# One expert tile of a mixture-of-experts stage is run inside the routing of the last attention batch

**Profiler page.** How to read it: one execution, slowest core, us unless ns; L and a number is a source line. 1 busy time by engine, 2 the same in 40 slices (tenths; PEclk the granted TensorE clock), 3 DMA queues, 4 the chain that set the end, 5 groups by cost and what they waited for, 6 DMA issues and landing times. The chain is left out here.

```text
span 737.0 us, 15391 instructions
## 1 busy us (share of the span) xinstructions
PE 708.6 (96%) x4496; PEld 621.7 (84%) x4496; DVE 611.5 (83%) x1519; ACT 448.0 (61%) x781; POOL 255.4 (35%) x228
## 2 busy tenths in 40 slices
PE   8999999999999999999999958999999999999994
PEld 6888888888888888888888836989999999999993
DVE  6776987996988887879878874989989999999992
ACT  4544436445555446455364516888979888898971
POOL 2321313322323323223133421545453545444541
PEclk9999999999999999999999969999999999999997
DMA  5411113203104103112120137676877777686700
GB/s 193 144 58 58 36 51 114 87 2 144 57 0 143 57 5 140 57 57 97 46 114 1 58 94 267 183 268 192 282 217 257 224 254 230 239 260 195 241 23 1
DMA packets 33990, 94.85 MB, mean 129 GB/s; under 512 B 8987, under 2 KB 14365, under 8 KB 31904
## 3 DMA queue, kind: packets, MB, share of 16 engines
q1 hardware_dynamic: 28064, 81.76, 33.3%
q0 software_dynamic: 5888, 12.67, 5.4%
HBM read 85.44 MB, written 14.48 MB: 136 GB/s over the span
## 5 line engine op out<-in xcount | busy, mean ns | idle before, releaser
L1341 PE MATMUL ps_pv<-v_hl,pt_hi 128*128 128x512 f32 x256 | 93.3, 398 | 0.7 <-DVE pt_lo L964 0.7
L556 POOL DMA_INDIRECT row_sb<-rows,tok x44 | 49.2, 1119 | 119.2 <-DVE xn L1262 114.9
L669 ACT ACTIVATE probs<-ps_s,neg_max 128x1536 f32<-128x1536 f32 x32 | 49.5, 1546 | 67.4 <-DVE neg_max L959 67.4
L494 POOL TENSOR_TENSOR v_hl<-v_raw,v_hl 128x1024 fp32r<-128x1024 f32 x18 | 43.1, 2395 | 124.1 <-ACT v_hl L639 124.1
L1333 PE MATMUL ps_s<-xt_hi,k_hi 128*128 128x256 f32 x276 | 78.8, 285 | 1.7 <-DVE xt_lo L1252 1.7
L1293 DVE TENSOR_TENSOR v_hl<-x_both,v_hl 128x512 fp32r<-128x512 f32 x92 | 63.4, 689 | 18.6 <-ACT v_hl L823 18.6
L1334 PE MATMUL ps_s<-xt_lo,k_hi 128*128 128x256 f32 x276 | 78.6, 285 | 0.0
L1335 PE MATMUL ps_s<-xt_hi,k_lo 128*128 128x256 f32 x276 | 78.6, 285 | 0.0
L814 ACT ACTIVATE x_both<-ps_s,vec 128x256 f32<-128x256 f32 x138 | 57.5, 468 | 33.3 <-PE ps_s L1335 33.3
L677 ACT ACTIVATE pt_hi<-ps_a 128x512 fp32r<-128x512 f32 x63 | 37.5, 596 | 57.1 <-PE ps_a L1417 56.7
L572 POOL DMA_INDIRECT out<-vn_f,tok_out x46 | 58.6, 1274 | 38.8 <-DVE vn_f L1275 20.8
(11 more groups left out here) (261 smaller groups left out, 2189.2 us busy)
## 6 DMA issues: line engine op xcount, KB each, us to landing
x<-in_keys_src SPq DMA_DIRECT2D x22, 512.0 KB, 5.1
k_raw<-in_keys_src SPq DMA_DIRECT2D x22, 512.0 KB, 5.4
v_raw<-in_vals_src SPq DMA_DIRECT2D x22, 512.0 KB, 7.2
k_raw<-in_keys_src SPq DMA_DIRECT2D x9, 1024.0 KB, 4.9
v_raw<-in_vals_src SPq DMA_DIRECT2D x9, 1024.0 KB, 4.9
rows<-row_sb SPq DMA_DIRECT2D x7, 1032.0 KB, 4.4
h_sb<-in_vals_src SPq DMA_DIRECT2D x11, 512.0 KB, 6.5
probs<-in_vals_src SPq DMA_DIRECT2D x11, 512.0 KB, 7.7
```

Of the source, the lines that this page charges most:

```text
L494: pool.tensor_tensor(*args, ALU.subtract).then_inc(ctx_lo_ok, 1)
L669: act.activation(probs[:], ps_s[:].rearrange("p a n -> p (a n)"), ACT.Exp, bias=neg_max[:, 0:1], scale=SCALE, accum_out=sums[:, par, t:t + ...
L1341: return pe.matmul(bank[:], ahi, b_hl.rearrange("p n d -> p (n d)"), start=first, stop=last)
```

**Old kernel.**

| | before |
|---|---|
| median of 3 runs | 738.69 us |
| profiled execution, its own time | 738.72 us |
| its span in the trace | 737.0 us |
| TensorE (PE) busy | 708.6 us, 96% |
| VectorE (DVE) busy | 611.5 us, 83% |
| ScalarE (ACT) busy | 448.0 us, 61% |
| GpSimd (POOL) busy | 255.4 us, 35% |

**Computes.**

```
x = x + attention(layernorm(x), ctx)      # 8 batches of 512 tokens, width 256, 1024 context keys + the 512 own
# then, per token, on h = layernorm(x):
aff    = h @ centroids.T ; assign = argmax(aff)              # one of 8 experts
xn     = layernorm(h) * ln_g[e] + ln_b[e]
y      = h + relu(xn @ w1[e].T + b1[e]) @ w2[e].T + b2[e]    # 256 -> 1024 -> 256
out    = x + sigmoid(aff[e]) * y + (1 - sigmoid(aff[e])) * h
```

**Change tried.** Tile 0 is no longer the first tile of expert 0. It is the first 256 tokens, among batches 0 to 4, of the expert that has most of them. Its expert is found on VectorE during batch 6 (`first_expert`), its weights are loaded as the "keys" and "values" of batch 8, its rows are gathered and turned during batch 7, and its first matmul is dealt out in pieces between the routing steps of batch 7. The second matmul follows the last table. The `meta` of tiles 2 and on is made after that; tile 1 always belongs to expert 0, so its weights are loaded without waiting for `meta`. The number of tiles stays 23. The idle matmuls on ones are gone. The buffers of tile 0 are a free value buffer (`g_first`) and `b2_first`; PSUM banks of the last routing are moved.

```diff
 # VectorE
+            def first_expert():
...
+                dve.wait_ge(seen_step, 1)
+                link(dve.max(seen_top[:], seen[:]))
+                link(dve.max_index(seen_i[:], seen_top[:], seen[:]))
+                link(dve.tensor_copy(meta_a[:, 0, 0:1], seen_i[:, 0:1]))
+                dve.tensor_scalar(meta_a[:, 1, 0:1], meta_a[:, 0, 0:1], float(RANKS), None, ALU.mult)
+                link(dve.tensor_scalar(used[:], iota_e[:, 0], meta_a[:, 0, 0:1], None, ALU.is_equal))
+                link(dve.tensor_scalar(meta_a[:, 1, 1:2], used[:, 0:1], float(HALVES), None, ALU.mult))
+                dve.tensor_copy(meta[:, :, 0:2], meta_a[:]).then_inc(meta_ok, 1)
+                dve.tensor_scalar(col_0[:], meta_a[:, 1, 1:2], -float(HALVES), None, ALU.add)
+                link(dve.tensor_tensor(used_step[:, 0:E - 1], used[:, 1:], used[:, 0:E - 1], ALU.subtract))
+                link(dve.tensor_scalar(used_step[:, 0:E - 1], used_step[:, 0:E - 1], float(HALVES), float(RANKS),
+                                       ALU.mult, ALU.add))
...
+                    if is_first_b(b) and t == 3:
+                        read_seen()
...
+                if is_first_b(b):
+                    first_expert()
                 if is_last(b):
+                    expert_x(0, 0)
                     gates(b - 1)
...
-            add_table(LAST - 1)
...
+            for n in range(FC // 2):
+                hidden_lo(0, n)
+            residual(0, 0, 0)
+            residual(0, 0, 1)
+            # (the chain of 12 small operations for meta of tiles 2 and on, ends with meta_ok)
+            w1_rest(1, 1, 0)
+            w1_rest(1, 1, 1)
+            expert_x(1, 1)
+            store_tile(0, 0, 0)
 # ScalarE
                     p_hi(b, t - 1, 2, ps_a)
+                    if is_last(b) and t == 3:
+                        expert_x(0, 0)
                     exps(b, par, t)
...
             turned_h_last(2)
+            hidden(0, 0, 0)
             ln(2, LAST)
...
             normalised(LAST)
+            hidden_hi(0, 0)
+            for n in range(1, FC // 2):
+                hidden(0, 0, n)
+                hidden_hi(0, n)
+            w1_part(1, 1, 0)
+            w1_part(1, 1, 1)
+            expert_x(1, 1)
 # TensorE
+                    if is_last(b) and t == 3:
+                        turn_rows(0, 0)
...
             turn_last_h(0)
             turn_last_h(1)
-            fill_table(LAST - 1)
+            first_matmul(0, 0, range(0, 2))
             pe.wait_ge(ht_ok, DC * LAST + DC)
             affinities(LAST, first_tiles)
+            first_matmul(0, 0, range(2, 3))
             turn_last_h(2)
+            first_matmul(0, 0, range(3, 4))
             pe.wait_ge(ht_ok, DC * LAST + DC + 1)
             affinities(LAST, last_tile)
+            first_matmul(0, 0, range(4, 6))
             rank(LAST)
+            fill_table(LAST - 1)
...
+            first_matmul(0, 0, range(6, 8))
             fill_table(LAST)
-            idle_matmuls(20)
-            turn_rows(0, 0)
-            idle_matmuls(3)
+            second_matmul(0, 0)
+            turn_rows(1, 1)
 # SyncE
+                if is_first_b(b):
+                    sp.wait_ge(meta_ok, 1)
+                    e = expert(0)
+                    load_k(b + 2, e + B)
+                    load_v(b + 2, e + B)
...
+                if is_last(b):
+                    # vec and b2 of tile 0
+                    second_w1(0)
...
+            second_w1(1)          # after the last rows are stored
+            second_w2(0)
+            second_w2(1)
 # GpSimd, at the start of the last batch
+                    pool.tensor_copy(tok[0][:], table[:, bass.ds(col, HALVES)]).then_inc(tok_ok, 1)
+                    for k in range(HALVES):
+                        gather(0, 0, k)
```

More of the change, by code:

```diff
@@ L35 @@
 MAXT = TOKENS // TILE
-META = TILES + 2
+META = TILES
+FIRST_B = B - 2
 GATE, REST = D, D + 4
@@ L193, in xattn_experts @@
         cnt = sb("cnt", [P, E])
-        over = sb("over", [P, E, MAXT])
+        over = ht[:, 0, 0:E * MAXT].rearrange("p (e m) -> p e m", e=E)
         tl = sb("tl", [P, E])
+        seen = sb("seen", [P, E])
+        seen_top = sb("seen_top", [P, E])
+        seen_i = sb("seen_i", [P, E], U32)
+        used = sb("used", [P, E])
+        used_step = sb("used_step", [P, E])
+        col_0 = sb("col_0", [P, 1])
+        meta_a = sb("meta_a", [P, 2, 2])
+        step_col = sb("step_col", [P, E])
         tl1 = sb("tl1", [P, E])
@@ L225, in xattn_experts, with rows_of, b2_of @@
         h1 = x_both
+        def rows_of(j, par):
+            return g_first if isinstance(j, int) and j == 0 else g[par]
+        def b2_of(j, par):
+            return b2_first if isinstance(j, int) and j == 0 else b2_all[par]
         o_sb = vn_f
-        ps_rank, ps_cnt = ps_ma[:, 0:QT * E], ps_mb[:, 0:E]
+        ps_cnt, ps_cnt_last = ps_mb[:, 0:E], ps_b[:, QT * E:QT * E + E]
         LAST = B - 1
@@ L240, in aff_bank, with rank_bank @@
                 return ps_ma[:, 0:QT * E]
-            return ps_s[:, 2, 0:QT * E] if tiles == first_tiles else ps_s[:, 1, DC * P:DC * P + QT * E]
+            return (ps_ma if tiles == first_tiles else ps_mb)[:, 0:QT * E]
         def table_bank(b):
-            return (ps_s[:, 0] if isinstance(b, int) and b == LAST - 1 else ps_ma)[:, 0:E * RANKS]
+            return (ps_mb if isinstance(b, int) and b >= LAST - 1 else ps_ma)[:, 0:E * RANKS]
+        def rank_bank(b):
+            return (ps_b if is_last(b) else ps_ma)[:, 0:QT * E]
         w_in = [sem(f"w{n}_in") for n in range(3)]
@@ L297, in batches, with is_first_b, before_last @@
             body(0, 0)
-            with eng.Fori(0, (B - 2) // 2) as i:
+            with eng.Fori(0, (B - 4) // 2) as i:
                 body(2 * i + 1, 1)
                 body(2 * i + 2, 0)
-            body(LAST, LAST % 2)
+            for b in range(B - 3, B):
+                body(b, b % 2)
+        def is_first_b(b):
+            return isinstance(b, int) and b == FIRST_B
+        def before_last(b):
+            return isinstance(b, int) and b == LAST - 1
         def tiles(eng, body):
-            body(0, 0)
             with eng.Fori(0, (TILES - 3) // 2) as i:
@@ L383, in body, with second_w1, second_w2, expert @@
                     load_x(b + 1, 1 - par)
-                if not is_last(b):
+                if is_first_b(b):
[3 more added lines that the diff above has]
+                    load_v(b + 2, e + B)
+                elif not is_last(b):
                     load_k(b + 2)
                     load_v(b + 2)
+                if is_last(b):
+                    e = expert(0)
+                    sp.wait_ge(pv_done, QT * LAST)
+                    sp.dma_start(vec[0][:], vecs[bass.ds(e, 1)].rearrange("o p n -> (o p) n")).then_inc(vec_in[0], 16)
+                    sp.dma_start(b2_first, b2[bass.ds(e, 1)].broadcast_to([P, D])).then_inc(vec_in[0], 16)
+                    sp.wait_ge(row_ok, LAST)
+                    second_w1(0)
                 if not isinstance(b, int) or b > 0:
                     store_rows(b - 1)
+            def second_w1(n):
+                sp.dma_start(w1_raw[1][n], keys_src[B, n * P:(n + 1) * P]).then_inc(w1_in[1], 16)
+            def second_w2(n):
+                c = slice(n * FC // 2, (n + 1) * FC // 2)
+                sp.dma_start(w2_raw[1][n], vals_src[B].rearrange("(p c) d -> p c d", p=P)[:, c]).then_inc(w2_in[1], 16)
+            def expert(j):
+                settle(sp, settled)
+                return sp.value_load(meta[0:1, 0, bass.ds(j, 1)], min_val=0, max_val=E - 1)
             batches(sp, body)
@@ L397, in _ @@
             sp.dma_start(last_rows[:, :, 0:REST], row_sb[:, :, 0:REST]).then_inc(rows_out, 16)
-            def expert(j):
-                settle(sp, settled)
-                return sp.value_load(meta[0:1, 0, bass.ds(j, 1)], min_val=0, max_val=E - 1)
+            second_w1(1)
+            sp.wait_ge(p_turned, KB * QT * B)
+            second_w2(0)
+            second_w2(1)
             def load_w(j, par):
@@ L429, in load_vec @@
                     sp.wait_ge(h1_ok, FC * (j - 1))
-                e = expert(j) if not isinstance(j, int) or j > 0 else 0
+                e = expert(j) if not isinstance(j, int) or j > 1 else 0
                 sp.dma_start(vec[par][:], vecs[bass.ds(e, 1)].rearrange("o p n -> (o p) n")).then_inc(vec_in[par], 16)
@@ L434, in _ @@
             sp.wait_ge(aff_ps, B + 1)
[L435 to L438, removed]
             load_vec(1, 1)
-            sp.wait_ge(row_ok, B + 1)
-            sp.wait_ge(norm_ok, QT * B)
-            load_w(1, 1)
+            sp.wait_ge(meta_ok, 2)
             sp.wait_ge(ctx_hi_ok, NPIECE * (B + 1))
@@ L447, in tile_body @@
             def tile_body(j, par):
[L448 to L452, removed]
+                if exists(j + 1):
+                    load_vec(j + 1, 1 - par)
+                if exists(j + 2):
+                    load_w(j + 2, par)
             tiles(sp, tile_body)
@@ L501, in body @@
```

(262 more changed lines are left out.)

71 lines of the change are left out of this document (31 added, 40 removed).

**Predicted.** TensorE was taken to bound both stages, but small VectorE steps, the gather and the row split the 24 us between them. Sum: 738.7 - 13 + 2 + 0.8 + 1 = 729.5 us, range 726 to 734 us.

**Outcome.** Change in run time: -1.2%.

| | before | after |
|---|---|---|
| median (4 runs each, same chip) | 738.54 us | 730.49 us |
| lowest to highest | 737.71 to 738.98 us | 728.49 to 731.38 us |
| profiled execution: own time, span | 738.72, 737.0 us | 729.61, 727.9 us |
| PE, DVE busy | 708.6, 611.5 us | 701.9, 616.0 us |

The ratio after to before is 0.9884, 95% interval 0.9854 to 0.9914: the kernel is faster by 1.2%, 8.05 us in the medians and 9.1 us in the spans of the two traces.

What follows compares the result with a forecast made beforehand.

Steps and rivals of the forecast that it cites:

- How much earlier tile 1 starts: At the hand-over between the stages: tile 1 starts at 447 us instead of 460.1 us, 13 us saved.
- settled tile: In the second stage: a tile's usual time, 11.9 us, the distance of two row turns (684.64 and 696.53 us).
- The start of tile 1 after: At the hand-over: 447 us, as VectorE has tile 0's low parts, residuals, tile table and two weight pieces ahead of its split.
- Finding the fullest expert in batch 6: Batch 6: about ten small VectorE steps, 2 us, ahead of xt_lo, with hardly any slack before the projection; nearly 2 us lost.
- Batch 7: In batch 7, four turns and the split of tile 0 cost 0.8 us.
- Pieces ahead of the affinities: In the routing: pieces of tile 0's first matmul ahead of the affinities hold it up by about 1 us.
- The second stage, taken as unchanged: Second stage, 23 tiles: the sum has no term for a gain or loss after tile 1's start.
- The way to the slower side: Hand-over: TensorE stays at low clock, tile 1 starts near 458 us, time 740 us; slower by over 0.2% given 0.04.
- The 96 matmuls: Hand-over, in the slower case: tile 0's 96 matmuls take the gap's length again.

**Why the prediction came out right, and which of its steps did not.**

The prediction said 729.5 us with a range of 726 to 734 us; measured were 730.49 us against 738.54 us before. The main cause of the gain is that TensorE's work for one tile of 256 tokens (tile 0), its first matmul above all, was moved into the gap between the last attention matmul and the next tile's, in which TensorE had mostly waited for small VectorE steps, a gather and a split. With that tile's first matmul (48 matmuls) put back behind the routing and all the rest of the change kept, the kernel took 736.81 us, 0.9986 of the time before with 1 inside the interval; in its trace the next tile started 7.4 us later than in the changed kernel, 1.6 us of it by a half clock in the last attention block of that execution and 5.8 us by the order; 2.7 of the 10.1 us by which that tile had come earlier were still there. With only the early loading of the next tile's weights added to the old kernel, it took 738.55 us, no gain.

- **How much earlier tile 1 starts, delays ahead of it left out: 13 us foreseen, 14.9 us measured.** The prediction let tile 1 start before the change at 460.1 us, when the low part of its weights was done. It started at 461.30 us, directly behind the last matmul of tile 0. Tile 0's place was 16.15 us long instead of the 11.9 us of a settled tile, because part of it ran at the half clock and its second matmul waited for the hidden values. The late weights had a part in that (ScalarE waited for them until 450.29 us): with them loaded early in the old kernel, the place was 13.3 us.
- **The start of tile 1 after.** The prediction put it at 447 us plus 3.8 us of delays, 450.8 us; it was 451.21 us. The reason given (VectorE has the table of tiles and the weight pieces ahead of the split of the rows) was not what held it, though only just: VectorE stood idle for 0.24 us before the split. TensorE's own second matmul ran until the row turn at 448.03 us, and turn, scale on ScalarE and split on VectorE took the 3.18 us to 451.21 us. From the last table to the first matmul it was 11.54 us (439.67 to 451.21) with the tile's work in it, and 10.29 us before (434.86 to 445.15) without: 1.25 us more.
- **Finding the fullest expert in batch 6: 2 us foreseen, 1.4 us measured.** The small steps did stand ahead of the split that the projection waits for. The projection started 1.61 us behind the last matmul ahead of it (364.14 to 365.75 us) instead of 0.24 us (363.88 to 364.12); 1.21 us of that stand in the trace as idle time.
- **Batch 7: 0.8 us foreseen, 3.5 us measured. This is the step that failed.** The prediction priced tile 0's turns and split and nothing else. The turns cost 0.4 us. What it left out was a collision of VectorE with GpSimd. GpSimd issues the tile's gathers ahead of its first split of the batch, so that split came later, and a variance step of VectorE waited for it for 2.98 us instead of 1.92 us; and VectorE reached the update of the token numbers 0.22 us after another split had started (417.84 and 417.62 us), not 0.40 us ahead of it as before (414.09 and 414.49 us), so that it took 2.21 us instead of 0.17 us. This slip of 0.62 us is as long as tile 0's own split, which stands some steps ahead in VectorE's order (414.85 us, 0.60 us to the next step); no run took that split alone away. Together the two waits cost 3.1 us, all on the path. With GpSimd's gathers behind the split and the update moved behind the next statistics, the kernel took 726.06 us.
- **Pieces ahead of the affinities hold the routing up by about 1 us: they did not.** From the last attention matmul to the last table it was 13.62 us (426.05 to 439.67) against 13.96 us (420.90 to 434.86). The pieces fitted into waits, and TensorE kept the full clock (1.00, 2.4 GHz, in 430 to 436 us, against 0.50 before), at which its own routing steps were shorter (1.30 instead of 1.50 us for the four matmuls of the last table). What the higher clock in the gap would give without moved work, no run shows.
- **The second stage, taken as unchanged, lost 1 us of the gain again.** Tile 1 started 10.1 us earlier, but its first matmuls ran at the half clock (0.50, 1.2 GHz, in 452 to 454 us) after the idle 2.58 us: its 48 matmuls took 7.3 us instead of 5.75 us, as long as those of tile 0 had before (7.31 us, 445.15 to 452.46). So tile 1 paid the slow start over again. And the rows of tile 2 came 1.19 us late; the old kernel lost 1.69 us to late rows one tile later. So 9.1 us arrived at the end.

By the traces the sum is 10.1 us at tile 1's start: 16.15 us of the tile's old place, less 4.81 us of delay up to the last table (0.26 us already there ahead of batch 6's wait, 1.37 us in it, 3.52 us in batch 7, less 0.34 us in the gap), less 1.25 us behind it. The foreseen gain was 1.9 us too small (13 against 14.9 us), the foreseen delays 1.0 us too small (3.8 against 4.8 us), and the 1 us lost again in the second stage was not foreseen. These errors nearly cancel: that the time fell near the middle of the range is in part luck.

Two things were read rightly: the gap was one of waits, not of TensorE work, so filling it cost the routing nothing; and the low clock there was not a reason against the change, since with the gap filled it stood at 1.00 there. The way to the slower side, a half clock through the whole hand-over with 740 us, did not happen: of tile 0's work, only some 3 us of the second matmul ran at 0.50 (442 to 444 us and a little around it). The 96 matmuls that the prediction gave a tile there are 80 in the trace, 48 and 32.

**What to carry to other kernels.**

Where a serial chain between two stages leaves the main engine idle, a piece of the next stage that does not depend on the end of the chain can be worth its whole place on the path, here 16 us less 1.25 us; count that place from the trace and not from a settled tile, and look whether the next piece now pays the slow start, as it did here. Then look in the trace, not in the waits alone, for what the new work on the helper engines does to others: a VectorE step on a handful of numbers with a duration of 2 or 3 us beside a GpSimd operation that ends at the same moment is a collision, and a change of order alone took most of two of them away here and brought 3.3 us in the traces, 4.4 us in the medians (726.06 against 730.49 us). A weight transfer started early need not be free either if small gathers that the path waits for follow it: here they landed 3.3 us later.

**What the runs showed of the hardware.**

- A VectorE tensor_scalar on 128x4 fp32 took 0.15 to 0.17 us alone and 1.92 to 2.98 us beside a GpSimd tensor_tensor on 128x1024, ending with it. VectorE's subtraction with one input in PSUM (pt_lo, 128x512) ran beside a GpSimd tensor_tensor at its usual 0.68 us.
- With 2 MB of weight transfers issued some 2 us ahead of them, the two gathers of a tile took 7.0 instead of 3.7 us from issue to landing, and came 3.7 us later at TensorE (row turn at 445.88 instead of 442.22 us).
- After the same 2.68 us of idle TensorE, with the same instructions ahead of it and in the attention block behind it, the granted clock stayed at 1.00 in one execution (the kernel after the change) and was 0.50 in 424 to 426 us in another (that kernel with tile 0's first matmul behind the routing). This may be why one kernel's runs lie up to 3 us apart (728.49 to 731.38 us after the change); no run here settles it.
